# A DLRM tower kernel: SyncE's order of stores and loads, and the layout and row counts of layer 1's turned operand

## The diff under test

The third chunk of layer 1 takes 72 rows (24 fields by 3 turns) and not 120, in the load, the product, the spread and the contraction. For that the rows of a chunk are ordered by turn first and field second (row m is field m % 24, turn m // 24), where before the field came first; selectors and weights follow. The store of `common` to DRAM reads 24 adjacent partitions and not every fifth. The source of a turned load has its two row dimensions in the new order: (turns, fields, columns) and not (fields, turns, columns). SyncE's program is split into four helpers, and the next tile's store of `common` and first half of turned loads now stand between the four unit loads of half 1.

```diff
+L1_ROWS = [F * min(J_CHUNK, JS - J_CHUNK * c) for c in range(L1_CHUNKS)]
...
-            def spread_units(t, slot, h):
+            def store_x1(t, h):
 
                 sp.wait_ge(x1_done, 2 * t + h + 1)
                 for half in range(2):
                     sp.dma_start(x1_dram[h][:, half * BLK:(half + 1) * BLK], x1[half * H:(half + 1) * H, h, :])\
                         .then_inc(x1_stored, 16)
+
+            def load_units(t, h, js):
+
                 sp.wait_ge(x1_stored, 64 * t + 32 * (h + 1))
-                for j in range(UNIT_GROUPS):
+                for j in js:
...
-            def turn_fields(t, h):
+            def store_x0(t, h):
 
                 sp.wait_ge(common_done, 2 * t + h + 1)
                 for first, rows in ((0, F), (F, X0_ROWS - F)):
                     sp.dma_start(x0_dram[h][first:first + rows, :],
-                                 common[0:rows * J_CHUNK:J_CHUNK, h * HALF:(h + 1) * HALF]).then_inc(x0_stored, 16)
+                                 common[0:rows, h * HALF:(h + 1) * HALF]).then_inc(x0_stored, 16)
+
+            def load_turned(t, h, cs):
+
                 sp.wait_ge(x0_stored, 64 * (t - 1) + 32 * (h + 1))
-                for c in range(L1_CHUNKS):
+                for c in cs:
...
-                    rows = x0_dram[h][c * J_CHUNK:c * J_CHUNK + F, :].rearrange("f (j x) -> f j x", j=1)
+                    rows = x0_dram[h][c * J_CHUNK:c * J_CHUNK + F, :].rearrange("(j f) x -> j f x", j=1)
                     steps = [list(d) for d in rows.ap]
-                    steps[1] = [HALF, J_CHUNK]
-                    sp.dma_start(turned[c][:, :], bass.AP(rows.tensor, rows.offset, steps)).then_inc(turned_in[c], 16)
-
-            for h in range(2):
-                spread_units(0, 0, h)
+                    steps[0] = [HALF, L1_ROWS[c] // F]
+                    sp.dma_start(turned[c][0:L1_ROWS[c], :], bass.AP(rows.tensor, rows.offset, steps))\
+                        .then_inc(turned_in[c], 16)
+
+            store_x1(0, 0)
+            load_units(0, 0, range(UNIT_GROUPS))
+            store_x1(0, 1)
+            load_units(0, 1, range(UNIT_GROUPS))
+            store_x0(1, 0)
+            load_turned(1, 0, range(L1_CHUNKS))
             for t in range(1, TILES):
-                for h in range(2):
-                    turn_fields(t, h)
-                for h in range(2):
-                    spread_units(t, t % 2, h)
+
+                store_x0(t, 1)
+                load_turned(t, 1, range(L1_CHUNKS))
+                store_x1(t, 0)
+                load_units(t, 0, range(UNIT_GROUPS))
+                store_x1(t, 1)
+                if t < TILES - 1:
+
+                    load_units(t, 1, (0,))
+                    store_x0(t + 1, 0)
+                    load_units(t, 1, (1,))
+                    load_turned(t + 1, 0, (0, 1))
+                    load_units(t, 1, (2,))
+                    load_turned(t + 1, 0, (2,))
+                    load_units(t, 1, (3,))
+                else:
+                    load_units(t, 1, range(UNIT_GROUPS))
...
-                rows = P if layer == "L2" else COMMON_ROWS
+                rows = P if layer == "L2" else L1_ROWS[c]
...
-            sel[:, (m // J_CHUNK + J_CHUNK * c + m % J_CHUNK) % F, SEL_L1 + c * COMMON_ROWS + m] = 1
+            sel[:, (m % F + J_CHUNK * c + m // F) % F, SEL_L1 + c * COMMON_ROWS + m] = 1
     for m in range(COMMON_ROWS):
-        sel[:, m // J_CHUNK, SEL_COMMON + m] = 1
+        sel[:, m % F, SEL_COMMON + m] = 1
```

More of the change, by code:

```diff
@@ L314, in spread_units @@
                     rows = x1_dram[h][j * UNITS:(j + 1) * UNITS, :].rearrange("v (u c) -> v u c", u=1)
-                    sp.dma_start(units[slot][:, j, h * HALF:(h + 1) * HALF], rows.to_broadcast([UNITS, FIELDS, HALF]))\
-                        .then_inc(units_in[slot][h][j], 16)
-            def turn_fields(t, h):
+                    sp.dma_start(units[t % 2][:, j, h * HALF:(h + 1) * HALF], rows.to_broadcast([UNITS, FIELDS, HALF]))\
+                        .then_inc(units_in[t % 2][h][j], 16)
+            def store_x0(t, h):
                 sp.wait_ge(common_done, 2 * t + h + 1)
@@ L560, in spread_item @@
                 _, c, _, h = what
-                spread_x0(SEL_L1 + c * COMMON_ROWS, COMMON_ROWS, x0_next, h, ring)
+                spread_x0(SEL_L1 + c * COMMON_ROWS, L1_ROWS[c], x0_next, h, ring)
             def contract(number, what, tile, buf):
@@ L738, in layer1_rows @@
     w = w.reshape(F, F, H)
-    a = np.zeros((L1_CHUNKS, F, J_CHUNK, H), w.dtype)
-    b = np.zeros((L1_CHUNKS, F, J_CHUNK, H), w.dtype)
+    a = np.zeros((L1_CHUNKS, J_CHUNK, F, H), w.dtype)
+    b = np.zeros((L1_CHUNKS, J_CHUNK, F, H), w.dtype)
     for j in range(JS):
@@ L743, in layer1_rows @@
             g = (f + j) % F
-            a[j // J_CHUNK, f, j % J_CHUNK] = w[f, g]
+            a[j // J_CHUNK, j % J_CHUNK, f] = w[f, g]
             if 0 < j < F // 2:
-                b[j // J_CHUNK, f, j % J_CHUNK] = w[g, f]
+                b[j // J_CHUNK, j % J_CHUNK, f] = w[g, f]
     return [np.ascontiguousarray(x.reshape(L1_CHUNKS, COMMON_ROWS, H).transpose(1, 0, 2)) for x in (a, b)]
```

## The program it belongs to

```python
B, F, D = (1024, 24, 16)                       # samples, fields, embedding width; H = 64 units a layer
e = stack([tbl_f[ids[:, f]] for f in range(24)], axis=1)          # gather: [B, 24, 16]

def _cin_forward(X0, Ws):                      # Ws[0]: [24*24, 64]; Ws[1], Ws[2]: [24*64, 64]
    F_ = X0.shape[1]
    Xk = X0
    outs = []
    for W in Ws:
        H_prev = Xk.shape[1]
        Wr = W.reshape(F_, H_prev, W.shape[1])
        Xk = jnp.einsum('bfd,bhd,fho->bod', X0, Xk, Wr)
        outs.append(Xk.sum(axis=2))
    return jnp.concatenate(outs, axis=1)

h = concatenate([_cin_forward(e, Ws), dense_ctx], axis=1)         # [B, 208]
y = relu(relu(h @ W_top1 + b_top1) @ W_top2 + b_top2) @ W_top3    # 208 -> 512 -> 256 -> 1
```

## The kernel as it stood

| | |
|---|---|
| median of 3 runs | 591.83 us (588.91 to 2025.89) |
| profiled execution | 587.28 us, span 585.4 us |
| PE busy | 396.5 us (68%), granted clock 0.904 |
| DVE busy | 306.0 us (52%) |
| ACT busy | 134.1 us (23%) |
| POOL busy | 188.4 us (32%), all of it gathers, the last starts at 394.1 us |
| DMA moved | 64.79 MB, 40.8% of 16 engines' span in SyncE's queue |

### One profiled run, no edit

How to read it: one execution, slowest core, us unless ns; L and a number is a source line. 1 busy time by engine, 2 the same in 40 slices (tenths; PEclk the granted TensorE clock), 3 DMA queues, 4 the chain that set the end, 5 groups by cost and what they waited for, 6 DMA issues and landing times.

```text
span 585.4 us, 6888 instructions
## 1 busy us (share of the span) xinstructions
PE 396.5 (68%) x2604; PEld 161.6 (28%) x2604; DVE 306.0 (52%) x305; ACT 134.1 (23%) x274; POOL 188.4 (32%) x196
## 2 busy tenths in 40 slices
PE   0011143674285479836996499746999999999996
PEld 0010000111021125301451135212543543542555
DVE  1010021391286157616683368516699599499930
ACT  1000100010131123303222123303343343341253
POOL 6777773047317600770047401770000000000000
PEclk9999999988589769986998589867999999999999
DMA  5000000674048533705565643705578568668200
GB/s 161 7 6 7 7 6 3 154 173 119 14 119 195 124 114 111 167 6 121 167 178 112 148 122 104 165 7 138 147 201 190 156 179 192 177 165 214 49 1 1
DMA packets 27205, 64.79 MB, mean 111 GB/s; under 512 B 7247, under 2 KB 10759, under 8 KB 27180
## 3 DMA queue, kind: packets, MB, share of 16 engines
q1 hardware_dynamic: 21036, 62.87, 40.8%
q0 software_dynamic: 6144, 1.59, 2.9%
HBM read 58.06 MB, written 6.38 MB: 110 GB/s over the span
## 4 chain that ended last, share of the span: by engine, by line
PE 44%; another core or an unknown queue 33%; ACT 6%; DMA 6%; issue 4%; POOL 4%; DVE 2%; SPq 1%; ACTq 0%; DVEq 0%
PE acc L580 27%; PE spread L554 4%; POOL emb L357 4%; PE misc L634 3%; ACT x0diag L458 2%; DMA units<-x_dram 2%; ACT x0parts L445 2%; PE misc L609 1%; DMA turned<-x_dram 1%; PE misc L625 1%; DMA x_dram<-common 1%; PE misc L618 1%; PE misc L605 1%; PE misc L597 1%
## 5 line engine op out<-in xcount | busy, mean ns | idle before, releaser
L385 DVE TENSOR_TENSOR pairs<-spread,units 128x1024 f32<-128x1024 f32 x192 | 225.7, 1217 | 137.2 <-remote 73.5
L357 POOL DMA_INDIRECT emb<-in_tbl,ids_sb x192 | 188.2, 980 | 206.5 <-DVE parts L287 146.8
L580 PE MATMUL acc<-pairs,w_sb 128*64 128x512 f32 x768 | 215.0, 668 | 4.3 <-DVE pairs L385 4.2
L554 PE MATMUL spread<-x0parts,sel 72*128 72x512 bf16 (+1 forms) x140 | 51.1, 456 | 83.6 <-issue 43.1
L580 PEld LDWEIGHTS acc<-pairs,w_sb 128*64 128x64 f32 x768 | 49.1, 146 | 91.3 <-issue 72.6
L385 DVE TENSOR_TENSOR pairs<-turned,common 120x1024 f32<-120x1024 f32 x42 | 51.1, 1218 | 22.9 <-DMA turned<-x_dram 22.4
L597 PE MATMUL misc<-ident_b,parts 128*72 128x128 bf16 x120 | 11.2, 247 | 75.3 <-DVE parts L287 37.2
L580 PE MATMUL acc<-pairs,w 120*64 120x512 f32 x180 | 51.2, 653 | 2.6 <-DVE z L390 2.0
L554 PEld LDWEIGHTS spread<-x0parts,sel 72*128 72x128 bf16 (+1 forms) x140 | 11.7, 121 | 134.6 <-issue 71.0
L445 ACT ACTIVATE x<-acc 128x512 f32<-128x512 f32 x31 | 18.6, 601 | 128.7 <-remote 90.7
L385 DVE TENSOR_TENSOR pairs<-spread,common 120x1024 f32<-120x1024 f32 x6 | 7.3, 1225 | 61.6 <-remote 59.3
(11 more groups left out here) (56 smaller groups left out, 197.9 us busy)
## 6 DMA issues: line engine op xcount, KB each, us to landing
units<-x_dram SPq DMA_DIRECT2D x64, 512.0 KB
turned<-x_dram SPq DMA_DIRECT2D x42, 480.0 KB
x_dram<-x SPq DMA_DIRECT2D x32, 128.0 KB
emb<-in_tbl,ids_sb POOLq DMA_INDIRECT x192
x_dram<-common SPq DMA_DIRECT2D x14, 96.0 KB
x_dram<-common SPq DMA_DIRECT2D x14, 56.0 KB
w_sb<-in_w SPq DMA_DIRECT2D x2, 384.0 KB
wt_sb<-in_wt SPq DMA_DIRECT2D x1, 512.0 KB
```

The lines of the kernel that those rows point to most:

```text
L357: pool.indirect_dma_start(out=e3[:, f, :], out_offset=None, in_=tables[f], in_offset=bass.IndirectOffsetOnAxis(ap=ids_sb[:, t, f:f + 1], a ...
L385: dve.tensor_tensor(pairs[buf][0:rows, :], source[0:rows, :], other[0:rows, h * HALF:(h + 1) * HALF], ALU.mult).then_inc(pairs_done, 1)
L554: last = pe.matmul(spread[ring][0:rows, half * BLK:(half + 1) * BLK], sel[:, first:first + rows], src[:, cols(h, half)], start=True, stop= ...
L580: last = pe.matmul(acc[half * H:(half + 1) * H, :], w, pairs[buf][0:rows, half * BLK:(half + 1) * BLK], start=first, stop=final)
```

## Measured

Run time went up by 5.4%.

The changed kernel takes 620.76 us (median of 10 runs) where the kernel before takes 588.74 us (median of 10): ratio 1.0544, 95% interval 1.0498 to 1.059. It is 5.4% slower. The direction was as forecast; the size was not: 672 us and a range from 628 us were forecast.

A forecast was written before the change was run, and what follows sets the result against it. The prediction took turned loads confined to 5 and 3 DMA engines to bound steps without a gather: from 587 us, +57 us for three such steps and +28 us for four with gathers gave 672 us, range 628 to 712.

The forecast's parts named there:

- TensorE bounds the steps without a gather: Steps without a gather: TensorE busy 43.85 of about 44 us, trailing DVE by three products, so the new order removes almost nothing.
- The 48 rows dropped from the third chunk are not on the path: Third chunk's turned load: the 192 KB saved on each were claimed not to be on the path.
- The number of engines is the largest one, up to 16, that divides the outermost counts of both sides: Turned loads: 12 of 16 engines before; outermost counts 5, and 3 in the last chunk, should give 5 and 3 engines.
- Each engine moves 15 GB/s, so a turned load takes 6.5 us and six a step 39 us: Turned loads: 96 KB on an engine at 15 GB/s takes 6.5 us, also the third; six a step are 39 us.
- A step without a gather grows from 44 to 62 or 64 us, +57 us for three: Three steps without a gather: turned loads 39 us, units 17, stores some 4, plus waits: 62 to 64 us each, +57 us.
- the waits between store and load: Steps without a gather: waits between store and load raise the 60 us of loads and stores to 62 to 64 us.
- Steps with a gather lose 7 us each, +28 us: Four steps with gathers: half 1's turned loads hide behind the gather, half 0 comes about 7 us later each: +28 us.
- The other side: Turned loads still spread over 12 or more engines, TensorE's steps stay at 44 us, time 585 us; within 2% had 0.11.

## Looking back

### Why the slowdown was forecast rightly and its size was not

The cause of the measured 5.4% (620.76 us against 588.74 us) is that the turned loads, which bring layer 1's operand from DRAM, run on 5 and 3 DMA engines, and not on 12, as their DMA shares say. The change put the 5 (or 3) turns outermost in the source of each load, where 24 fields had stood; in the changed kernel the DMA share in stretches of turned loads is 0.32 at 128 to 131 GB/s and 0.18 at 72 GB/s, where it had been 0.66 to 0.72 at 203 to 224 GB/s. With these loads issued turn by turn, 24 rows outermost, and all else of the change kept, the kernel took 586.95 us against 589.36 us of the kernel before. And the kernel before, with its turned loads cut so that 4 fields stood outermost, took 654.1 us at a share of 0.25.

- **TensorE bounds the steps without a gather, so the new order alone removes almost nothing: right.** With the new order alone the kernel took 588.74 us (median of 10, two of them faster at 578.48 and 585.34 us) beside 589.36 us. DVE's longest wait for a turned operand fell from 5.6 to 3.1 us, but TensorE, three products behind, was busy 43.85 of 44 us already.
- **The 48 rows dropped from the third chunk are not on the path: right, and they could not be.** The third load shrank from 480 to 288 KB and at the same time from 5 engines, which its two neighbours use, to 3, so each engine still has 96 KB to move: 288 KB at 72 GB/s is 4.1 us, 480 KB at 128 GB/s is 3.8 us. With all loads on 12 engines again the 72 rows and the new order together gave 0.4%. SyncE's queue moved 2.75 MB less in a kernel that was 32 us slower.
- **The number of engines is the largest one, up to 16, that divides the outermost counts of both sides: right.** It gives 16 for the unit loads (share 1.08 at 250 GB/s), 12 for 24 rows (0.75 where each turn was a load of its own), 5 for (5, 120), 3 for (3, 72) and 4 for (4, 20), and the windows' shares fit all five. In each of these the source's count alone gives the same number, so the runs do not show that the destination's count takes part. The Trainium skill, "DMA: Bandwidth & Descriptors", section on why a DMA increments its semaphore by 16 and not by 1, states the rule for both patterns, "as the instruction carries it"; the shares agree. Where 24 rows were only described as 4 groups of 6, the instruction carried them merged to 24, and the kernel took 588.73 us at shares of 0.76 and 0.79.
- **Each engine moves 15 GB/s, so a turned load takes 6.5 us and six a step 39 us: wrong, and this is the step that failed.** That put 96 KB on an engine at the rate of a stretch of unit loads. 15 GB/s is what an engine gets when all 16 are at work and share 240 to 250 GB/s. With 5 at work each moves 26 GB/s (128 / 5), with 3 it is 24 (72 / 3), with 4 it is 26 (103 / 4). A turned load then takes 3.8 us (480 KB at 128 GB/s), six take 23 us. The profile before had a sign of it: with 12 engines, 203 GB/s is 17 an engine and 224 GB/s is 19, both above 15. The Trainium skill, "DMA: Bandwidth & Descriptors", section "Specifications", gives about 27 GiB/s (29 GB/s) for an engine; the measured 24 to 26 are a little under that. By it the estimate would be 3.4 us a load.
- **A step without a gather grows from 44 to 62 or 64 us, +57 us for three: the right mechanism, the size wrong by that term and by the waits.** They grew from 44.4 to 53.1 us, +26 us. Taking the 16 us of the mis-sized loads (39 - 23) off the forecast leaves 44 us of engine time and a step of 46 to 48 us. So a second term was mis-sized, the other way: the waits between store and load, put at 2 to 4 us a step. With the right rate the forecast would have been of a small slowdown, and the clear one that it gave owes part of its size to the wrong rate. In the step from 406 to 459 us SyncE waits 30.8 us for its own small stores, issued behind turned and unit loads, where it waited 12.2 us in the step from 405 to 449 us before, and 11.9 us with the loads of the changed kernel issued turn by turn. So the loads reach the path less by their own time than by what they hold up in the same queue. TensorE, idle for at most 0.7 us of a step before, is idle for 4.2 to 6.7 us, and its granted clock over a step falls from 1.00 to between 0.92 and 0.98 (0.50 right after 3 us without a matmul); the forecast had no term for the clock. How the missing 5 to 7 us divide among these, no run separates. SyncE's waits for its stores in these two stretches (total us, times, longest), first before, then after:

```profile
SPq L334 <- DMA x_dram<-common: 8.8, 2, 4.7
SPq L315 <- DMA x_dram<-x: 3.4, 2, 1.7
```

```profile
SPq L321 <- DMA x_dram<-x: 20.1, 3, 11.1
SPq L343 <- DMA x_dram<-common: 10.7, 2, 9.8
```

- **Steps with a gather lose 7 us each, +28 us: wrong.** The first gather of the last tile moved from 363.71 to 368.37 us, and the unit loads at the end of these steps from 401.30 to 406.13 us, +4.8 us for all of them. That fits the same term, as turned loads of 23 us a step, and not 39, nearly fit beside a step that already takes 65 us, but no run tests these steps by themselves.
- **The other side, that the loads would still spread over 12 engines and the time be 585 us,** did not occur; it is what the kernel does (586.95 us) once the loads are issued turn by turn.

### What to carry to other kernels

Before the dimensions of a DMA's access pattern are swapped, look at what stands outermost in the source: a small count there (5, 4 or 3 here) can confine a load to a few engines, though it has 120 or 72 rows. In the profile this is seen in a stretch of that load alone, as a DMA share near k/16 with the time on one queue; fewer bytes and a lower total DMA share do not mean faster loads. Price such a load by the rate of an engine among as few as it has, not by the rate in a stretch where all 16 are busy, and price with it the small stores behind it that a later load waits for: here SyncE waited 30.8 us a step for them, and 12.2 us before.

### What the runs showed of the hardware that I had not expected

The total rate falls less than the number of engines: 16 engines moved 250 GB/s, 12 moved 194 to 224, 5 moved 128 to 131, 4 moved 103 to 105 and 3 moved 72, which is 15.6, 16 to 19, 26, 26 and 24 GB/s an engine (the number of engines read from the DMA share). So going from 16 engines to 5 halves the rate and does not divide it by three. Which resource the 16 share at 250 GB/s, no run here tells. And 13 loads of 96 KB for a half, instead of 3 of 480 or 288 KB, cost the kernel nothing (586.95 us against 589.36 us), though SyncE spent 5.2 us on issuing them and not 2.3.
